# A later request for the next block's input, result rows in group order, and gather operands made on GpSimd

### What does this kernel compute?

```python
def layer(x):                                   # x: (32, 2048, 1024) float32
    # attention: 8 query heads of 128, one shared key/value head, causal
    q = x @ Wq + bq; k, v = split(x @ Wkv + bkv); q += pe; k += pe
    probs = softmax(causal(q k^T / sqrt(128)))
    x = layernorm(x + concat_heads(probs @ v) @ Wo)
    # mixture of 32 x 4 experts of width 32, over groups of 32 tokens
    logits = x @ Wc + bc + tie                  # per token, expert and set
    perm = (logits == max over the group's 32 tokens)
    permuted = perm^T x                         # one row per group and expert
    inner = relu(permuted @ W1 + b1)
    result = perm (inner @ W2 + b2)             # rows go back to their tokens
    return layernorm(x + result)
```

### What does the change do?

Three things. The program's estimate of when a spill has landed grows by 25 us (blocks 0 to 2) or 15 us (later blocks), so that the request for the next block's x is written later into SyncE's queue; the output projection is taken up only when that request has been written. The ReLU writes `inr` with even and odd groups of a pair apart, so that a result row's partition holds two neighbouring groups: `rp_scratch` is laid out by expert and group, a round is stored by one request with runs of 4 KB where there were two with runs of 2 KB, and the read of a piece has a stride of 128 KB between partitions where it had 64 KB, with the same runs of 8 KB. In the expert phase the four operands of the third block (`spread_out` from `pmc`) are made by GpSimd, where VectorE made them.

```diff
         spill_tok[(s, tt)] = P.dma("gpsimd", dx2[s, tt * 128: tt * 128 + 128, :], buf, f"d_sp{t4}", [t2])
+
+        P.when[spill_tok[(s, tt)]] += 25.0 if n < 3 else 15.0
         xw_free[t4] = spill_tok[(s, tt)]
         when_reached([xw_free[t4]], lambda: load_x(n + 1, t4))
...
-    def spread_out(dst, src, off, after):
+    def spread_out(dst, src, off, after, put=None):
 
-        return P.dve(lambda e: e.tensor_tensor(
+        return (put or P.dve)(lambda e: e.tensor_tensor(
             view(dst, 0, (128, 4), (1, 128)), view(src, off, (0, 4), (1, 128)),
-            view(msk, 0, (1, 4), (0, 128)), ALU.mult), [const_tok["msk"]] + list(after), cost=0.5)
+            view(msk, 0, (1, 4), (0, 128)), ALU.mult), [const_tok["msk"]] + list(after), cost=0.7)
...
         for i in range(4):
-            ready[2] = spread_out(operand[8 + i], pmc, i * 128, [pmt_tok[blocks[2]], pr_free[i // 2]])
+            ready[2] = spread_out(operand[8 + i], pmc, i * 128, [pmt_tok[blocks[2]], pr_free[i // 2]], P.pool)
...
                         dst = bass.AP(inr.tensor, inr.offset + 32 * b * inr.ap[0][0] + r * 2048 + b * 32,
-                                      [[inr.ap[0][0], 32], [128, 16], [1, 32]])
-                        src = tmp[b * 32: b * 32 + 32, r * 512: r * 512 + 512].rearrange("p (a g) -> p a g", g=32)
+                                      [[inr.ap[0][0], 32], [256, 8], [128, 2], [1, 32]])
+                        src = bass.AP(tmp.tensor, tmp.offset + 32 * b * tmp.ap[0][0] + r * 512,
+                                      [[tmp.ap[0][0], 32], [64, 8], [1, 2], [2, 32]])
...
             def store():
-                for half in range(2):
-                    rps_tok[(s, rr)] = P.dma(
-                        "sync", bass.AP(drp.tensor, drp.offset + (half * 4096 + rr * 256) * 1024,
-                                        [[1024, 128], [128 * 1024, 2], [1, 1024]]),
-                        view(rpn[k], half * 1024, (2048, 2), (1, 1024)),
-                        f"d_rps{k}", scat_done.get(s - 1, []) + evs)
+                rps_tok[(s, rr)] = P.dma(
+                    "sync", bass.AP(drp.tensor, drp.offset + 8 * rr * 65536,
+                                    [[2048, 128], [4 * 65536, 2], [1, 2048]]),
+                    rpn[k].rearrange("p (a d) -> p a d", a=2),
+                    f"d_rps{k}", scat_done.get(s - 1, []) + evs, size=1048576)
                 rpn_free[k] = rps_tok[(s, rr)]
...
     def load_rpe(s, tt):
         i = rpe_place(s, tt)
-        src = bass.AP(drp.tensor, drp.offset + (tt // 8 * 4096 + tt % 8 * 4) * 1024, [[32768, 128], [1, 4096]])
+        src = bass.AP(drp.tensor, drp.offset + tt * 4096, [[65536, 128], [1, 4096]])
...
             chain["WO"] += spread(
-                [(lambda: (n - 1, 7) in at_tok and len(wo_tok) == 4, lambda t4=t4: [at_tok[(n - 1, 7)], xw_tok[(n - 1, t4)]],
+                [(lambda t4=t4: (n - 1, 7) in at_tok and len(wo_tok) == 4 and (n - 1, t4) in xw_tok, lambda t4=t4: [at_tok[(n - 1, 7)], xw_tok[(n - 1, t4)]],
                   lambda t4=t4, hf=hf: unit_wo(n - 1, t4, hf)) for t4 in range(4) for hf in range(2)],
```

### Where does the old version spend its time?

One profiled execution on the slowest core, in us unless ns is written; L12 is line 12 of the kernel. 1 busy time (PEld: TensorE's weight loads), 2 busy tenths in 40 slices (PEclk: granted clock), 3 DMA queues, 4 the chain that ended last, 5 costly groups with the idle time before them and its releaser, 6 DMA issues.

```text
span 1833.2 us, 36120 instructions; the slowest of 8 cores (1795.7 to 1833.2 us)
## 1 busy us (share of the span) xinstructions
PE 1535.1 (84%) x15030; PEld 831.1 (45%) x15296; DVE 1138.6 (62%) x2302; ACT 986.9 (54%) x1416; POOL 523.0 (29%) x906
## 2 busy tenths in 40 slices
PE   4899999899979988888987989878997999776633
PEld 2465666535535555434544645433553646322100
DVE  1565444787555657886654565887655565776745
ACT  3554656376847536265764725357574847156500
POOL 1144040304012154701203062530302134730046
PEclk9999999999999999999999999999999999889855
DMA  8999992436566698943748597953647679868997
GB/s 206 222 137 150 152 199 36 158 119 168 176 195 205 212 296 251 276 153 99 230 140 228 190 259 272 268 202 140 179 150 201 218 227 341 269 233 280 345 271 308
DMA packets 120965, 383.18 MB, mean 209 GB/s; under 512 B 10000, under 2 KB 29488, under 8 KB 107616
## 3 DMA queue, kind: packets, MB, share of 16 engines
q1 hardware_dynamic: 84096, 282.10, 48.8%
q0 software_dynamic: 36560, 97.70, 23.6%
q10 hardware_dynamic: 144, 1.05, 0.2%
HBM read 281.19 MB, written 148.90 MB: 235 GB/s over the span
## 4 chain that ended last, share of the span: by engine, by line
PE 59%; DMA 18%; DVE 10%; ACT 5%; issue 4%; POOL 2%; SPq 2%; POOLq 0%; another core or an unknown queue 0%; DVEq 0%; ACTq 0%
PE X L522 11%; PE X L418 10%; PE S L494 9%; PE X L597 7%; PE X L737 7%; DMA xTb<-xT 5%; DMA rp_scratch<-rpn 5%; DMA rpe<-rp_scratch 4%; PE X L854 3%; PE S L761 3%; ACT pr L501 3%; DVE pTn L541 2%; SPq L95 2%; PE X L456 1%; DMA y<-x2f 1%
## 5 line engine op out<-in xcount | busy, mean ns | idle before, releaser
L501 ACT ACTIVATE pr<-S 128x1024 bf16<-128x1024 f32 (+2 forms) x640 | 563.3, 901 | 322.2 <-PE S L494 316.1
L522 PE MATMUL X<-vS,pr 128*128 128x129 bf16 x4352 | 363.1, 220 | 27.0 <-DVE pTn L541 24.3
L522 PEld LDWEIGHTS X<-vS,pr 128*128 128x128 bf16 x4352 | 286.0, 98 | 148.1 <-DVE pTn L541 54.4
L494 PE MATMUL S<-qT,kT 128*128 128x512 bf16 (+3 forms) x1188 | 321.3, 345 | 12.3 <-DVE e1tmp L787 4.7
L405 ACT CAST rpn<-X 128x512 bf16<-128x512 f32 x280 | 162.2, 590 | 152.5 <-PE X L854 106.7
L597 PE MATMUL X<-w_o,atT 128*128 128x512 bf16 x969 | 231.2, 383 | 9.5 <-ACT rpn L405 5.5
L418 PE MATMUL X<-xTb,w_q 128*128 128x512 bf16 x843 | 202.3, 385 | 7.0 <-ACT atT L405 1.9
L405 ACT CAST gq<-X 128x512 bf16<-128x512 f32 x270 | 153.2, 588 | 95.5 <-PE X L737 70.4
L406 DVE CAST gq<-X 128x512 bf16<-128x512 f32 x242 | 163.9, 689 | 34.6 <-PE S L761 10.6
L425 DVE SCALAR_TENSOR_TENSOR qT<-X,bq_s,pe_s 128x512 bf16<-128x512 f32 x116 | 86.9, 749 | 120.5 <-PE X L418 120.4
L854 PE MATMUL X<-w2s,inr 128*128 128x512 bf16 x358 | 128.2, 382 | 33.2 <-ACT rpn L405 11.0
(11 more groups left out here) (137 smaller groups left out, 1959.6 us busy)
## 6 DMA issues: line engine op xcount, KB each, us to landing
rp_scratch<-rpn SPq DMA_DIRECT2D x128, 512.0 KB, 5.7
rpe<-rp_scratch SPq DMA_DIRECT2D x56, 1024.0 KB, 11.7
xw<-x SPq DMA_DIRECT2D x64, 512.0 KB, 8.1
w1s<-cw SPq DMA_DIRECT2D x32, 1024.0 KB, 6.0
x_scratch<-xw POOLq DMA_DIRECT2D x60, 512.0 KB, 8.4
x2f<-x_scratch SPq DMA_DIRECT2D x52, 512.0 KB, 7.3
y<-x2f POOLq DMA_DIRECT2D x52, 512.0 KB, 9.7
w2s<-cw SPq DMA_DIRECT2D x48, 512.0 KB, 4.7
```

The costliest lines, as they stand in the source:

```text
L494: t = P.pe(lambda e, kc=kc, q0=q0, col=col, w=w, slot=slot: e.matmul(S[sl][:, col: col + w], kT[slot][:, (kc % 4) * 128: (kc % 4) * 128 + ...
L501: ex = P.act(lambda e: e.activation(out=pr[pl][:, 0: width], in_=S[sl][:, 0: width], func=AF.Exp, bias=-CSHIFT, scale=SCALE), [pr_free[pl] ...
L522: t = P.pe(lambda e, kc=kc, q0=q0, col=col, sub=sub, c0=c0, slot=slot: e.matmul(PV[sub // 2][:, c0: c0 + 129], pr[pl][:, col + sub * 128 - ...
```

### How long did it take before?

| what | us |
|---|---|
| median of 3 runs | 1826.83 |
| fastest run | 1825.36 |
| the profiled execution's own time | 1834.76 |
| its span on the slowest core (core 2) | 1833.2 |
| the other cores' spans | 1795.7 to 1831.6 |
| TensorE busy | 1535.1 (84%) |
| VectorE busy | 1138.6 (62%) |
| ScalarE busy | 986.9 (54%) |
| GpSimd busy | 523.0 (29%) |

### What was predicted before the run?

The prediction took TensorE to bound most of the span and the DMA engines its end. Gains of 6.5 (stores), 9 (x request) and 5 us (GpSimd), about 20 us, gave 1807 us, range 1786 to 1828 us.

### What happened to the run time?

New time over old: 0.9935, so faster.

| | before | after |
|---|---|---|
| median of 5 runs, us | 1829.25 | 1816.79 |
| fastest run, us | 1825.36 | 1815.23 |
| ratio, 95% interval | | 0.9935 [0.9917, 0.9953] |
| span of the profiled execution, us | 1833.2 (core 2) | 1815.2 (core 4) |
| TensorE busy, us | 1535.1 | 1562.3 |

The kernel is about 12 us faster, 0.65%. (Some matmul records are missing from the trace of before, so the busy times of TensorE are not to be compared closely.)

The account below looks back on a forecast made before the run.

Parts of the forecast that it names:

- The forecast of a small gain: Whole kernel: about 20 us faster, 1807 us; within 2% of the time before given a chance of 0.83.
- The request for x: SyncE's queue: asking for the next x load later clears the wait behind spills; 9 us over the three middle stretches.
- SyncE's 425.5 us behind spills: SyncE's queue: it stands 425.5 us behind spills of normalised rows, since the next x load and everything behind it wait.
- TensorE pays little for the queue: TensorE's waits: only 13.8 us for xT and 29.4 us for result rows, 18 of these in the tail.
- The 4 KB runs: Stores in the tail, some 62 us at about 340 GB/s: at 380 GB/s the tail gains 6.5 us.
- halfway between 340 and 420 GB/s: Tail stores: 4 KB runs reach half the difference to the reads of 8 KB runs, 380 GB/s.
- where the prediction saw little to gain: Earlier batches: their stores overlap with attention, so larger store runs gain little there; no size given.
- GpSimd, forecast at 5 us gained: Expert phase starts: TensorE waits 6.0 and 6.7 us for operands; four of eight move to GpSimd, 5 us gained.

### Why the prediction came out, and why its reasons did not

The forecast of a small gain held: 1807 us was predicted, 20 us less than before, and 1816.79 was measured, 12 us less, inside the range. The reasons given for it were mostly wrong.

**The main cause was left out.** The gain comes from the order in which the program lays out TensorE's work when it is built. The change also raises the builder's estimate of one spread-out operand from 0.5 to 0.7 us. With that number alone changed, and not one operation, the kernel took 0.9946 [0.9925, 0.9968] of the time before; the whole change with that number put back took 1.0004 [0.9980, 1.0028]. The new order places three pieces of the output projection in a row where it had mixed each with pieces of the second product. TensorE's waits for VectorE to clear the projection's bank fall from 10.6 to 5.7 us, and the projection's own waits for a bank from 5.5 to 1.4 us (one core, that number alone changed); the second product's stretches of the first three batches shorten by 9.8 us together in the trace of that run, and by 19.6 us in that of the whole change. How much of the gain each wait makes is not shown: with 0.9 us the waits for the projection's bank were as few and the time was 1.0006 [0.9989, 1.0023]. The list of what the change does counted three parts and left this line out, and the prediction has no term for it.

**The request for x, forecast at 9 us in the middle stretches: nothing.** The step that failed took SyncE's 425.5 us behind spills for time that someone needs. Moving the requests back in SyncE's queue alone, with every other engine's order kept, cut that wait to 214 us and left the time at 1.0008 [0.9983, 1.0033]; the change of x with the new order that comes with it took 1.0018 [0.9994, 1.0042]. TensorE's waits for xT and for result rows, the rows that should have moved, stayed at 11.9 us (13.8 before) and 29.1 us (29.4). The prediction had noted that TensorE pays little for the queue and then still counted 9 us.

**The 4 KB runs, forecast at 6.5 us in the tail: about the right size, by another way and most likely in another place.** Alone they took 0.9973 [0.9946, 1.0000] of the time, and the mean of the eight cores' spans fell from 1808.3 to 1802.4 us. The step that failed put the stores' rate halfway between 340 and 420 GB/s because the reads have larger runs. With half the packets (3,765 for 7,813 in 45 us) the stores moved 324 GB/s, where they had moved 336, on the slowest cores, and 352 for 344 in the mean of eight; nothing near 380. The tail of the traces was not shorter beyond their spread (154.1 us for 155.3 and 155.6 in two kernels of the same order), while the second product's stretches in the first three batches, where the prediction saw little to gain, were some 4 us shorter together; one execution each, so this is likely and not shown. The reads' 420 GB/s did not come from their runs either: two neighbouring cores that store at the same time move 346 and 339 GB/s, the same two reading at the same time 326 and 327, and one of them reads at 422, with the same runs of 8 KB, when the other moves 52. The Trainium skill's page "HBM Reference", section "Specifications (TRN2)", gives a core about 358 GB/s when both cores of a pair stream, and about 425 when it streams alone; these traces agree with it, if the two cores start together, which they do not tell. No run here had one core store alone.

**GpSimd, forecast at 5 us gained: none.** With these operands alone moved, the time was 1.0014 [0.9986, 1.0042]. The step that failed took a second engine for free time. An operand takes 1.036 us on GpSimd and 0.681 us on VectorE, and in the last expert phase TensorE waited 11.6 us for the four where it had waited 6.7 (10.9 to 13.4 over the cores, for 4.9 to 6.7). In the first three phases the wait was for the other four operands, which stay on VectorE (6.0 us before, 5.4 after). The Trainium skill's page "GPSIMD Engine Reference", section "4.1 Engine selection", calls GpSimd about twice as slow for elementwise work with two inputs; here the ratio is 1.036 / 0.681 = 1.5.

Together: the ratios of the four parts alone, the estimate, the rows, the later x and GpSimd, multiply to 0.9946 x 0.9973 x 1.0018 x 1.0014 = 0.995, and the whole measured 0.9935 [0.9917, 0.9953]. Without the estimate the other three multiply to 1.0005, and the whole change with the estimate put back measured 1.0004. So the number came out by luck: two terms that did not exist, 9 and 5 us, stood in for one that had not been seen. Open is whether an estimate near the measured duration gives a better order as such: 0.6 gave 0.9969 [0.9948, 0.9990] and 0.9 gave 1.0006 [0.9989, 1.0023], which fits, but in 0.9 a new wait of 3.6 us in the second batch took a part of the gain, and where the rest went is open.

### What carries over to other kernels?

Where a program lays out its own order from a cost model, a number in the model is part of the change: compare the order of the instructions before and after, and run each part with the order held, or the effect of the layout is put down to the part. Time that a queue spends waiting was worth nothing here; look whether an engine on the path waits for what stands behind it, and read that engine's row first. When an operand moves to another engine, use its duration there and what that engine still has ahead of it, not the wait that it is to remove. When two transfers run at different rates, look at what the neighbouring core moves at the time before putting it down to their form.

### What did the runs show of the hardware that was not expected?

- Stores with runs of 4 KB moved no more per second than with 2 KB (324 and 336 GB/s in 45 us on the slowest cores, 352 and 344 in the mean of eight).
- The rate of one core went with what its neighbour moved: 346 and 339 GB/s while both stored, 326 and 327 while both read with runs of 8 KB, and 422 for the same reads while the neighbour moved 52. The times are counted from each core's own first instruction.
- ScalarE took 659 ns for a ReLU that reads every second float, and 628 ns for one that reads adjacent ones (means of 48 instructions of 32 x 512, core 2, with the 4 KB runs alone and before). VectorE, which does the fourth of each group, took 544 ns in both (means of 16).
- Neighbouring cores end far apart: 1828.9 and 1799.8, 1833.2 and 1806.2, 1803.3 and 1831.6, 1795.7 and 1821.7 us in the profile of before. In each pair one core lags, here by 26 to 29 us, and a lagging one sets the metric. In the other runs of this kernel the two of a pair end 5 to 52 us apart. What holds one back was not tried.
